# Five result chunks added inside the last routed steps, and a reordered opening of the weight products

## What was changed

In the opening two identity products instead of eight stand ahead of M. The first tile's transpose moves from ahead of A's products to their middle, the product MG from behind A's last product to ahead of its last two. For the first tile alone the value product (with M) comes before the query product (with A), and the wait for A stands between them. ScalarE copies MT ahead of the first XX.

At the end five chunks instead of three are added between the gate products of the routed steps, the two new ones in steps 65 to 68, and SyncE writes all five; fetches of chunks 0 to 4 stand two loads earlier. SyncE fetches both halves of the last chunk, of which ScalarE fetched one, and ScalarE waits for no stores any more; ScalarE writes chunks 5 and 6 instead of 3 to 6.

```diff
-FETCH_AT = [66, 67, 68, 69, 70]
-N_SOON, ADD_AT = 3, [59, 61, 63]
+FETCH_AT = [64, 65, 66, 67, 68]
+N_SOON, ADD_AT = 5, [59, 61, 63, 65, 67]
...
-WARM, WARM_ON = 5, 8
+WARM, WARM_ON = 5, 2
...
-        def fetch_last(eng, k):
-
-            eng.dma_start(yf[:, LAST, k, :, :], yv[:, k, LAST, :, :]).then_inc(yf_in[LAST], 16)
-
...
             stores_in(sp, LATER, STORED)
-            fetch_last(sp, 0)
+            fetch(LAST)
             write_last(sp, 0)
...
                 b = projected(s)
+                if s == -TV_LEAD:
+                    mm(b[:, P:P + VG + E], XX[:, n, :], M_sb[:, :], start=True, stop=True)
+                    pe.wait_ge(A_rdy, 1)
+                    mm(b[:, 0:P], A_sb[:, :], XX[:, n, :], start=True, stop=True).then_inc(tl_mm, 1)
+                    return
                 mm(b[:, 0:P], A_sb[:, :], XX[:, n, :], start=True, stop=True)
...
             i.then_inc(M_mm, 1)
-            transposes(-XT_LEAD)
             pe.wait_ge(wqk_lo_in, 32)
             for c in range(FC):
                 if c == FC // 2:
                     pe.wait_ge(M_rdy, 1)
                     pe.wait_ge(gwT_rdy, 1)
                     nc.tensor.transpose(pO[:, P:2 * P], M_sb[:, 0:P], identf[:, :]).then_inc(MT_mm, 1)
+                    transposes(-XT_LEAD)
                     pe.wait_ge(wqk_hi_in, 32)
+                if c == FC - 2:
+                    pe.wait_ge(MT_rdy, 1)
+                    mm(pO[:, 0:E], MT, M_sb[:, VG:], start=True, stop=True).then_inc(MG_mm, 1)
                 i = mm(pS[0][:, 0:P], wq_sb[:, c, :], wk_sb[:, c, :], start=c == 0, stop=c == FC - 1)
             i.then_inc(A_mm, 1)
-            pe.wait_ge(MT_rdy, 1)
-            mm(pO[:, 0:E], MT, M_sb[:, VG:], start=True, stop=True).then_inc(MG_mm, 1)
             transposes(1 - XT_LEAD)
-            pe.wait_ge(A_rdy, 1)
             pe.wait_ge(MG_rdy, 1)
...
+                if s == -XT_LEAD:
+                    act.wait_ge(MT_mm, 1)
+                    copy(MT, pO[:, P:2 * P], ACT.Copy).then_inc(MT_rdy, 1)
                 if has_xx(s):
                     out_xx(s)
                 if s == -XT_LEAD:
-                    act.wait_ge(MT_mm, 1)
-                    copy(MT, pO[:, P:2 * P], ACT.Copy).then_inc(MT_rdy, 1)
                     act.wait_ge(A_mm, 1)
...
-            stores_in(act, 0, STORED)
-            fetch_last(act, 1)
             for c in range(N_SOON, N_LATER):
```

## The computation

```python
x = L0_attn_in_features                                   # (4, 1024, 128)
n = layernorm(x)
q, k, v = n @ w_q.T, n @ w_k.T, n @ w_v.T                 # width 1024
att = softmax(causal(q @ k.T / sqrt(1024)))
x = x + (att @ v) @ w_o.T
n = layernorm(x)
scores, sel = top_k(softmax(n @ gate_w.T), 2)             # 8 experts
y_e = (silu(n @ w1[e]) * (n @ w3[e])) @ w2[e]             # hidden width 256
out = x + sum over the two chosen e of scores_e * y_e
```

## The kernel as it stood

| what | value |
|---|---|
| time, median of 3 runs | 236.2 us (235.7 to 236.48) |
| the profiled execution's own time | 237.44 us |
| its span in the trace | 235.7 us |
| TensorE (PE) busy | 224.9 us, 95% |
| VectorE (DVE) busy | 181.8 us, 77% |
| ScalarE (ACT) busy | 147.5 us, 63% |
| GpSimd (POOL) busy | 161.5 us, 69% |
| chain that ended last, share of the span | PE 83%, POOL 5%, DMA 3%, DVE 3%, ACT 2% |
| fetch of w_v issued at | 1.69 us |
| last addition of a fetched chunk | starts 232.23 us, 0.42 us long |
| last write issued at | 232.94 us |

### Profiler output for the unedited kernel

How to read it: one execution, slowest core, us unless ns; L and a number is a source line. 1 busy time by engine, 2 the same in 40 slices (tenths; PEclk the granted TensorE clock), 3 DMA queues, 4 the chain that set the end, 5 groups by cost and what they waited for, 6 DMA issues and landing times.

```text
span 235.7 us, 6380 instructions
## 1 busy us (share of the span) xinstructions
PE 224.9 (95%) x1794; PEld 207.2 (88%) x1795; DVE 181.8 (77%) x848; ACT 147.5 (63%) x397; POOL 161.5 (69%) x206
## 2 busy tenths in 40 slices
PE   6999999999999989999999999999999999999990
PEld 5977887998879957878799999999999999999990
DVE  2559898888989589996888889856565757599894
ACT  2157787777777767664679673847474757576420
POOL 6512327878888888868888777777777777777600
PEclk9999999999999999999999999999999999999998
DMA  6999900111111111114214445634333333697468
GB/s 214 308 319 337 251 6 17 44 37 46 34 44 40 38 47 46 36 49 109 66 59 105 101 108 137 160 99 113 90 102 107 91 104 98 182 314 265 130 210 253
DMA packets 31978, 28.95 MB, mean 123 GB/s; under 512 B 4152, under 2 KB 26560, under 8 KB 31952
## 3 DMA queue, kind: packets, MB, share of 16 engines
q1 hardware_dynamic: 25216, 18.60, 29.2%
q0 software_dynamic: 4128, 8.59, 10.6%
q10 hardware_dynamic: 2608, 1.45, 2.1%
HBM read 16.34 MB, written 12.29 MB: 121 GB/s over the span
## 4 chain that ended last, share of the span: by engine, by line
PE 83%; POOL 5%; DMA 3%; DVE 3%; ACT 2%; issue 2%; ACTq 0%
PE scores L770 14%; PE turned L770 13%; PE scores L642 12%; PE weighed L703 10%; PE scores L793 7%; PE turned L668 5%; POOL expert_rows L544 4%; PE mixed L793 3%; PE weighed L793 3%; PE mixed L657 3%; PE mixed L656 2%; DMA TL<-L_attn_w_o 2%; PE scores L789 2%; PE scores L629 1%; PE mixed L730 1%
## 5 line engine op out<-in xcount | busy, mean ns | idle before, releaser
L555 POOL DMA_INDIRECT choice_rows<-ysb,ycol x65 | 63.2, 973 | 19.8 <-issue 12.5
L544 POOL DMA_INDIRECT expert_rows<-rows,slots x64 | 64.4, 1007 | 17.4 <-issue 13.3
L911 ACT ACTIVATE Wt<-W 128x512 f32 x71 | 44.1, 625 | 15.7 <-issue 15.7
L642 PE MATMUL scores<-XX,TL 128*128 128x512 f32 (+3 forms) x96 | 38.1, 506 | 0.2 <-ACT TL L884 0.2
L770 PE MATMUL scores<-xT,Wt 128*128 128x128 f32 x288 | 38.1, 275 | 0.0
L703 PE MATMUL weighed<-TL,PT 128*128 128x136 f32 x272 | 37.1, 281 | 0.8 <-ACT PT L894 0.4
L770 PE MATMUL turned<-xT,Wt 128*128 128x128 f32 x280 | 37.1, 275 | 0.0
L703 PEld LDWEIGHTS weighed<-TL,PT 128*128 128x128 f32 x272 | 33.6, 190 | 1.8 <-issue 1.7
L770 PEld LDWEIGHTS scores<-xT,Wt 128*128 128x128 f32 x288 | 35.0, 192 | 0.1
L770 PEld LDWEIGHTS turned<-xT,Wt 128*128 128x128 f32 x280 | 34.1, 192 | 0.0
L1039 DVE TENSOR_REDUCE negmax<-scores 128x1 f32<-128x128 f32 (+7 forms) x32 | 23.5, 734 | 4.9 <-PE scores L642 4.9
(11 more groups left out here) (196 smaller groups left out, 455.0 us busy)
## 6 DMA issues: line engine op xcount, KB each, us to landing
xt<-expert_rows SPq DMA_DIRECT2D x71, 66.0 KB
TL<-choice_rows SPq DMA_DIRECT2D x15, 256.0 KB, 3.8
W<-L_ffn_w SPq DMA_DIRECT2D x2, 1024.0 KB, 9.5
out<-X ACTq DMA_DIRECT2D x9, 128.0 KB
choice_rows<-ysb,ycol POOLq DMA_INDIRECT x65, 2.3
X<-L_attn_in_features SPq DMA_DIRECT2D x2, 512.0 KB, 7.5
expert_rows<-rows,slots POOLq DMA_INDIRECT x64, 2.4
out<-X SPq DMA_DIRECT2D x5, 128.0 KB
```

Of the source, the lines that this page charges most:

```text
L544: nc.gpsimd.indirect_dma_start(xs, bass.IndirectOffsetOnAxis(ap=slots[:, u, k:k + 1], axis=0), rows[:, u % ROWS_RING, k, :], None).then_in ...
L555: nc.gpsimd.indirect_dma_start(yb, bass.IndirectOffsetOnAxis(ap=ycol[:, q, 0:1].bitcast(u32), axis=0), ysb[:, q, :], None).then_inc(y_out[ ...
L642: i = mm(pS[u % 2][:, c:c + n * P], TL[:, token_tile(u), 0:P], keys, start=not last, stop=True, skip_group_check=last)
L911: copy(Wt[:, j % RING, :], W[:, ds(w * (SET // WIDE), SET)], ACT.Copy).then_inc(Wt_rdy, 1)
```

## Measured

The edit hardly moved the run time (+0.28%).

The changed kernel took 236.89 us (median of 42 runs, 236.17 to 238.26) against 236.12 us for the kernel before (42 runs, 235.35 to 237.81). The ratio is 1.0028, with a 95% interval of 1.0018 to 1.0039: slower by a little, 0.7 us.

What follows compares the result with a forecast made beforehand. TensorE was taken to bound the kernel almost throughout, with fetches, vector additions and writes setting the time only at the very end. Sum: 236.2 - 1.5 (opening) + 1.3 (end) = 236.0 us, range 234.8 to 237.2.

Steps and rivals of the forecast that it cites:

- forecast of no change: Whole kernel: 236.0 us, with a time within 0.3% of the kernel before likeliest, chance 0.40.
- minus 1.5 for the opening: Opening: first TL copy, at 14.72 us before, comes about 1.5 us earlier, and all that follows is a chain behind it.
- plus 1.3 for the end: End: later fetches finish the last additions about 234.2 us instead of 232.65; last write leaves at once, plus 1.3 against 232.94.
- M end 1.3 us earlier: Opening: two identity products instead of eight end near 7.8 us; M starts sooner but its passes get slower.
- the reordering behind it: Opening, after M: value product and product of M with the gate stand in TensorE's earlier gaps, about 0.2 us more.
- the right mechanism: End: chunk 4's writes and sixteen waits delay SyncE's four fetches from 222.00 to about 226 us; VectorE's data lands from about 229.
- the way to slower that the prediction named: End: six 256 KB fetches share one bandwidth, last lands near 232.7; opening gives only 1.0: 237.1 us. Slower by over 0.3%: 0.25.

## Afterwards

### Why the forecast of no change missed a small loss

**The main cause.** The change makes the opening about 1.0 us shorter (alone 235.45 against 236.26 us, ratio 0.9958) and the end about 1.4 us longer (alone 237.64 us, ratio 1.0053); both together measured 0.7 us slower, ratio 1.0028. The product of the two ratios, 1.0011, agrees with that within their intervals. The end gets longer because SyncE works in program order: its fetches of chunks 5 and 6 stand behind its write of chunk 4, and this write waits for an addition in step 68. With the writes of chunks 3 and 4 moved behind the fetches, and nothing else changed, the same kernel took 234.39 us, 2.5 us less than the changed one by the medians and 0.9% less than the kernel before.

The forecast was 236.0 us, minus 1.5 for the opening and plus 1.3 for the end. The measured 236.89 us lies in its range (234.8 to 237.2), but the sum had the kernel faster by 0.2 us and it came out 0.7 us slower. Where the time lies in each trace, in us:

| kernel | own time, against its kernel's median | first TL copy | from there to TensorE's last pass | to the last write's issue | to the span's end |
|---|---|---|---|---|---|
| before | +1.3 | 14.72 | 214.69 | 3.53 | 2.76 |
| opening alone | +0.3 | 13.03 | 214.55 | 3.61 | 2.81 |
| two identity products instead of eight, nothing else | -0.1 | 12.72 | 214.79 | 3.46 | 2.83 |
| end alone | +0.8 | 14.09 | 214.70 | 5.66 | 2.25 |
| after | 0.0 | 13.12 | 214.36 | 5.43 | 2.29 |
| after, writes of chunks 3 and 4 behind the fetches | -0.9 | 12.60 | 214.41 | 2.34 | 2.35 |
| after, four chunks | -0.2 | 12.89 | 214.58 | 2.60 | 2.23 |

**The step that failed is the size of the opening: forecast minus 1.5 us, measured minus 1.0 (0.8 by the medians).** The forecast had M end 1.3 us earlier and the reordering behind it give 0.2 us more. The traces of the two halves show what came in place of both terms, as far as single traces can:

- M started 1.4 us earlier (7.54 against 8.96), where the forecast's times for the start (about 7.8 against 9.75) are 1.95 us apart. TensorE was through with two identity products and a wait of 0.22 us for w_v in 1.28 us, but the eight had taken only 2.67 us (2.92 in the trace that the forecast was built on). M then ran 2.22 instead of 1.95 us, and so ended 1.15 us earlier, not 1.3.
- From M's end to the first TL copy it took 3.27 us, and 3.18 with the unchanged opening: of the 0.2 us nothing shows against the unchanged opening. In the kernel with two identity products and no other change that stretch was 3.53 us, so in these traces the reordering only made good what an early M lost behind it.
- In the changed kernel's trace TensorE also waited 0.55 and 0.17 us for w_k, for which the forecast had no term. That is the trace in which w_o was turned fastest; in the three other traces with this opening no wait for w_k shows, so no steady cost is shown.

The forecast was also built on a long execution (237.44 us by its own time, the median is 236.12). TensorE began to turn w_o at 4.90 us there and at 4.46 to 4.60 in the six other traces, and the eight identity products took 0.25 us longer than in the other trace with an unchanged opening; together these make the 0.63 us between the two first TL copies (14.72 and 14.09). The late w_o shifts both sides of the forecast's subtraction and cancels in it, the slow products don't. The 14.09 is itself of an execution 0.8 us above its median, so the difference of the two halves (1.06 us) is close to the measured gain in part by luck. How the rest of the 1.3 us of excess was spread is open; from the first TL copy on, the trace of before is like the two others with an unchanged end to within 0.1 us.

**The end was forecast by the right mechanism, and its sum came out nearly right by two errors that offset each other.** The prediction had SyncE held back by chunk 4's writes and sixteen waits, VectorE idle until data from about 229 us, and 1.3 us of loss. In the kernel with the changed end alone the data was there at 229.22 us. But its TensorE was 0.6 us earlier than in the trace that the prediction was built on, so data and additions were later than forecast against it: the fetches took 3.0 to 4.7 us to land. The forecast took 2.84 us as the least, the figure of one fetch by ScalarE; the four fetches of SyncE in the same trace had taken 2.5 to 4.0. Counted from TensorE's last pass, the last write's issue came 2.1 us later than before (5.7 against 3.5). Against this stood a term that the sum left out: from that issue to the end of the span it took 2.25 instead of 2.76 us. All traces with eight writes on ScalarE's queue ahead of the last one have about 2.8 us there, all with four or six have 2.2 to 2.4; that the queue is the reason is not shown. Net 1.6 us from that count, 1.4 measured.

**Some 0.4 us of the miss belongs to neither half.** The whole change cost 0.7 us by its ratio, and the product of the halves' ratios gives 0.3; the intervals are wide enough for that, and no run says more.

**Of the way to slower that the prediction named, half happened.** It said that six fetches share one rate, so that the last lands near 232.7 us, and that with an opening of 1.0 us the time would be 237.1 us; it took this for the less likely case. Measured: 236.89 us. The opening was that small. But the last chunk's fetches held nothing up: in the changed kernel VectorE stood still for those of chunk 5 (3.36 us) and chunk 6 (0.56 us) and had none to wait for afterwards. That 237.1 us is so near is partly luck.

Between the opening and TensorE's end nothing was lost, as forecast (214.36 to 214.79 us from the first TL copy to TensorE's last pass, in the table). So the opening's gain travels through the whole kernel, and the end decides what is left of it.

**In these runs it is a threshold and not a price per chunk.** With four chunks instead of five SyncE sends the fetches at 220.37 us instead of 223.48, and the kernel took 234.29 us, ratio 0.9911, the same as with five chunks and the writes behind the fetches. The stores that the fetches need land at about the same time as the fourth chunk's writes are issued; the fifth chunk's addition ends only at 222.0 us. Counted from TensorE's end, the fetches then go 3.4 us later than the stores would let them, and that cost 2.5 us.

The Trainium skill, page "DMA: Bandwidth & Descriptors", section "Anatomy of one DMA — SWDGE (gpsimd) path", says that DMA engines don't wait on semaphores and that a wait happens on the issuing sequencer, before dispatch. The changed kernel's chain agrees: SyncE's first fetch goes at 223.48 us, right behind the write and the waits; with the writes moved behind the fetches it went at 219.61 us, when the store landed that it needs.

### What to carry to other kernels

An engine that issues both early writes and late loads is one stream: put a write whose data comes late behind every load that could already go, and compare, for each wait in that stream, when it is released with when the transfers behind it are ready anyway. Moving work into earlier steps pays only if what it releases isn't ahead of the transfers that the end depends on; here one place in the order was worth 2.5 us, more than the whole opening. And before a stage of one trace is sized, its execution's own time should be held against the median: one that is 0.5% long has its excess somewhere, and here at least 0.6 of the 1.3 us lay in the stage that was being forecast, by comparison with a second trace.

### What the runs showed of the hardware

- Six fetches of 256 KB in a row, most of which took SyncE 0.43 us to issue (one of the six 1.1 us), took 3.0 to 4.3 us each to land in the changed kernel and 3.0 to 4.7 in the one with the changed end alone. Four in a row took 2.5 to 4.0 before, and ScalarE's one fetch, with nothing but writes issued behind it, took 2.84. The Trainium skill, page "DMA: Bandwidth & Descriptors", section "Issuing engines are not separate DMA queues", says that all issuing engines share the same 16 DMA engines and interleave on them. No run here changes that alone. The nearest is the changed kernel with its writes behind the fetches: SyncE alone fetched the last chunk, and the kernel took 234.39 us, so no loss shows against sharing it with ScalarE.
- A wait that is already fulfilled isn't free: sixteen of them took 0.5 us of SyncE's stream, and most writes and fetches took it 0.34 to 0.47 us each to issue.
- The pace of TensorE's first passes differs between executions of the same instructions. Turning w_o (eight passes) took 1.43 us in one trace and 1.97 to 1.98 in the six others. The granted clock reads 1.00, the 2.4 GHz level, in every stretch of the opening, slow passes and fast ones alike, so the passes have to be read themselves. The Trainium skill, page "TensorE: Matmul & The Clock Gate", section "Part 1: The HAM clock gate (the "warmup" mystery)", says that the point where passes become fast varies from run to run; the traces agree in that, with the 0.5 us of this difference.
